# Copies of the turned source tiles placed behind the first norm, two scores taken ahead of the divisions, and unread matmuls in one self attention

## What was changed

Three edits. ScalarE's prologue takes the squares and the norm of batch 0 before the five copies of turned sources, and TensorE waits for these copies only ahead of the first self attention; two unread matmuls go away there, and four others are written to bank 2 in place of bank 0. In the cross attention of batch 0 VectorE takes score 2 before the division of group 2, and scores 3 and 4 before the division of group 3, so that three scores are left behind the divisions in place of five. The self attention of batch 1 gets ten unread matmuls, in six places.

```diff
@@ ScalarE, prologue
+                first_squares(0)
+                first_norm_T(0)
                 for m in range(AHEAD):
                     act.wait_ge(srcTA_ps, m + 1)
                     nc.scalar.activation(srcT_ahead[m][:].rearrange("p t c -> p (t c)"), ps[AHEAD_BANKS[m]],
                                          ACT.Copy).then_inc(srcTA_ok, 1)
-                first_squares(0)
-                first_norm_T(0)
                 self_attention(0, tail=False)
@@ TensorE, fill() of self_attention
+                        if loaded and not rest:
+                            if where == "maxima":
+                                keep_clock(6, 2)
+                            if (where, g) in (("turned", 0), ("first pair", 0)):
+                                keep_clock(6, 1)
+                            if g in (2, 3) and where == "second pair":
+                                keep_clock(FILL, 3 if g == 2 else 1)
+                            if (where, g) == ("turned", 3) or where == "last values":
+                                keep_clock(FILL, 1)
@@ TensorE, prologue
                 turn(X_BANK, X, X1T_ps)
-                pe.wait_ge(srcTA_ok, AHEAD)
-                keep_clock(0, 2)
                 pe.wait_ge(X1T_ok, 1)
...
                 v_.then_inc(qkv_ps, 1)
-                keep_clock(0, 4)
+                keep_clock(X_BANK, 4)
+                pe.wait_ge(srcTA_ok, AHEAD)
                 self_attention(0, tail=False, rest=False)
@@ VectorE, cross_attention
-                    scores_of(n + 1, 1)
+                    early = 0 if rest else 1
+                    for i in range(1, 2 + early):
+                        scores_of(n + 1, i)
                     divide(b, 1, 2)
-                    scores_of(n + 1, 2)
+                    for i in range(2 + early, 3 + 2 * early):
+                        scores_of(n + 1, i)
                     clear(1)
                     divide(b, 1, 3)
...
                     bias_of_update(b)
-                    for i in range(3, 6):
+                    for i in range(3 + 2 * early, 6):
                         scores_of(n + 1, i)
```

## The program it belongs to

```python
# end of the first layer: 8 filtered versions of x per batch, o is (B, C, 8, L)
scores = jnp.einsum('bl,bckl->bck', q, o)
x = jnp.einsum('bck,bckl->bcl', jax.nn.softmax(scores, axis=-1), o)
# second layer; B = 16, 256 tokens of 256 values, 16 heads of 16
t = rmsnorm(tokens, attn_norm_w) * (1.0 + 0.1 * jnp.tanh(scale))[:, None, :] + shift[:, None, :]
q, k, v = jnp.split(t @ qkv_w.T + qkv_b, 3, axis=-1)
q, k = apply_rope(split_heads(q)), apply_rope(split_heads(k))
tokens = tokens + merge_heads(masked_attn(q, k, split_heads(v), valid)) @ out_w.T + out_b
query, src = rmsnorm(tokens, sq_norm_w), rmsnorm(seq_tokens, s_norm_w)
attended = merge_heads(masked_attn(query @ wq.T + bq, src @ wk.T + bk, src @ wv.T + bv, svalid)) @ mha_out_w.T
gate = jax.nn.sigmoid(jnp.concatenate([tokens, update], axis=-1) @ gate_w.T + gate_b)
tokens = tokens + gate * update
h = rmsnorm(tokens, ffn_norm_w); g, val = jnp.split(h @ gu_w.T + gu_b, 2, axis=-1)
return tokens + jax.nn.silu(g) * val @ down_w.T + down_b
```

## Where the time went without the edit

| | before |
|---|---|
| time, median of 3 runs | 1631.78 us (1629.95 to 1633.54) |
| profiled execution, its own time | 1635.79 us |
| its span | 1634.0 us |
| PE busy | 1552.0 us (95%) |
| DVE busy | 1192.2 us (73%) |
| ACT busy | 856.3 us (52%) |
| POOL busy | 289.7 us (18%) |
| mean granted clock of TensorE | 0.987 |

### Profiler output for the unedited kernel

One profiled execution on the slowest core, in us unless ns is written; L12 is line 12 of the kernel. 1 busy time (PEld: TensorE's weight loads), 2 busy tenths in 40 slices (PEclk: granted clock), 3 DMA queues, 4 the chain that ended last, 5 costly groups with the idle time before them and its releaser, 6 DMA issues.

```text
span 1634.0 us, 34249 instructions
## 1 busy us (share of the span) xinstructions
PE 1552.0 (95%) x12212; PEld 1096.9 (67%) x12212; DVE 1192.2 (73%) x2885; ACT 856.3 (52%) x1622; POOL 289.7 (18%) x468
## 2 busy tenths in 40 slices
PE   7999998999999999999999999999999999999988
PEld 6677665666676666676666666666666666666666
DVE  6799976776777777776767676777676767777753
ACT  5788864445454545554545454545454454545442
POOL 4678843101010101010101010101010101000000
PEclk9999999998999999999999999999999999999999
DMA  8344433411020202020101010101010102010100
GB/s 282 143 185 190 183 154 126 131 56 58 25 72 17 77 10 77 12 63 11 59 10 55 12 51 16 51 16 51 14 54 6 61 6 61 6 61 6 61 1 13
DMA packets 43242, 103.96 MB, mean 64 GB/s; under 512 B 5248, under 2 KB 22304, under 8 KB 42944
## 3 DMA queue, kind: packets, MB, share of 16 engines
q1 hardware_dynamic: 40672, 96.09, 17.2%
q0 software_dynamic: 2176, 7.22, 1.2%
q10 hardware_dynamic: 352, 0.09, 0.0%
HBM read 61.55 MB, written 41.84 MB: 63 GB/s over the span
## 4 chain that ended last, share of the span: by engine, by line
issue 66%; PE 9%; POOL 5%; DVE 2%; ACT 2%; DMA 0%; POOLq 0%; SPq 0%; ACTq 0%; DVEq 0%
PE bank L1390 2%; PE bank L1370 2%; PE bank L1465 1%; POOL tok2b L1096 1%; POOL tok0b L1049 1%; POOL rstd L1084 1%; ACT Pt L1179 1%; PE bank L1363 0%; PE bank L1485 0%; DMA rope_sin<-in_t_sin 0%; PE bank L1445 0%; POOL mse L1042 0%; DVE QS L1937 0%; PE bank L1385 0%; POOL rstd L1044 0%
## 5 line engine op out<-in xcount | busy, mean ns | idle before, releaser
L1179 ACT ACTIVATE Pt<-bank 128x1024 f32<-128x1024 f32 x256 | 262.1, 1024 | 233.0 <-PE bank L1390 233.0
L1390 PE MATMUL bank<-QKT 32*128 32x256 f32 x2048 | 293.9, 404 | 25.0 <-ACT Pt L1179 3.7
L1390 PEld LDWEIGHTS bank<-QKT 32*128 32x128 f32 x2048 | 177.1, 186 | 145.7 <-ACT Pt L1179 68.1
L1385 PE MATMUL bank<-QKT 32*128 32x256 f32 x2048 | 271.1, 402 | 2.7 <-ACT QKT L1167 2.7
L1465 PE MATMUL bank<-X3T,w_gu 128*128 128x256 f32 x1024 | 252.6, 386 | 0.8 <-ACT X3T L1232 0.7
L1465 PEld LDWEIGHTS bank<-X3T,w_gu 128*128 128x128 f32 x1024 | 187.5, 192 | 29.0 <-DVE VP L1895 4.6
L1937 DVE TENSOR_REDUCE QS<-bank 128x4 f32<-128x1024 f32 x128 | 155.1, 1223 | 57.6 <-PE bank L1385 56.0
L1937 DVE TENSOR_REDUCE QX<-bank 128x4 f32<-128x1024 f32 x128 | 153.8, 1221 | 45.4 <-PE bank L1385 44.6
L1385 PEld LDWEIGHTS bank<-QKT 32*128 32x128 f32 x2048 | 166.1, 185 | 15.9 <-issue 7.6
L1084 POOL TENSOR_TENSOR rstd<-mse,mhalf 128x1 f32<-128x1 f32 x32 | 18.9, 607 | 878.9 <-DVE mse L2011 878.9
L1172 ACT ACTIVATE QKT<-bank 128x256 f32<-128x256 f32 x128 | 49.1, 384 | 226.8 <-PE bank L1413 226.8
(11 more groups left out here) (310 smaller groups left out, 2741.9 us busy)
## 6 DMA issues: line engine op xcount, KB each, us to landing
o<-stored SPq DMA_DIRECT2D x68, 512.0 KB, 3.3
stored<-o SPq DMA_DIRECT2D x64, 512.0 KB, 2.6
src<-in_fside SPq DMA_DIRECT2D x17, 256.0 KB, 2.7
X<-in_x SPq DMA_DIRECT2D x16, 256.0 KB, 6.3
images<-hid SPq DMA_DIRECT2D x5, 799.0 KB, 4.4
out_dram<-res SPq DMA_DIRECT2D x15, 256.0 KB, 2.2
KX<-images SPq DMA_DIRECT2D x5, 512.0 KB, 3.5
qrow<-in_cond SPq DMA_DIRECT2D x17, 128.0 KB, 3.3
```

Of the source, the lines that this page charges most:

```text
L1179: nc.scalar.activation(Pt[:, g % 2, 2 * pair:2 * pair + 2].rearrange("p j t c -> p (j t c)"), psum[:, 4 * 512:6 * 512], ACT.Exp).then_inc( ...
L1385: return nc.tensor.matmul(ps[j][:, qt * C:(qt + 1) * C], QKT[j * HP:(j + 1) * HP, g, qt * P:(qt + 1) * P], QKT[j * HP:(j + 1) * HP, g, C:2 ...
L1390: return nc.tensor.matmul(ps[4 + j % 2][:, kt * C:(kt + 1) * C], QKT[j * HP:(j + 1) * HP, g, C + kt * P:C + (kt + 1) * P], QKT[j * HP:(j + ...
```

## Forecast, written ahead of the run

TensorE waiting in turn for GpSimd, VectorE and ScalarE in the prologue and the attentions of batches 0 and 1 was taken as the bound; 0.8 + 1.4 + 2.0 + 3.4 = 7.6 us, taken as 7, gives 1625 us, range 1621 to 1629.5.

## Timing with the edit

Change in run time: -0.31%.

The changed kernel takes 1625.70 us (median of 9 executions, 1623.44 to 1629.52) against 1631.92 us (median of 9, 1627.15 to 1633.54). The ratio is 0.9969 with a 95% interval of 0.9955 to 0.9983: faster by 0.31%, which is 5.1 us, with 2.8 to 7.3 us inside the interval. The two medians are 6.2 us apart.

The account below looks back on a forecast made before the run.

Parts of the forecast that it names:

- The scores taken ahead: Cross attention of batch 0: scores 3 and 4, 0.7 us each, leave the tail, so the maxima begin 1.4 us earlier.
- The clock: Self attention of batch 1: clock stays up in two places where it fell to 0.50, saving about 2.0 and 3.4 us.
- the shorter wait and the unread matmuls: Self attention of batch 1: together, at about 0.43 us per unread matmul, all in waits, expected to keep the clock up.
- the 0.8 us: Prologue: squares of batch 0 end about 2.4 us earlier, only 0.9 us come off, some 0.8 us left after the clock falls.
- The first half of that term: Prologue: GpSimd's power for the sources runs ahead of batch 0's mean, so only 0.9 of about 2.4 us come off.
- The second half: Prologue: TensorE's clock falls here as before, which leaves some 0.8 us of the 0.9 us.
- The rival: Clock falls anyway, ten unread matmuls at 0.86 us each delay the maxima's turns: about 1636 us; slower by over 0.2%: 0.04.

## Review

### Why the prediction was right, and where it was not

**The main cause.** The kernel is faster mainly because TensorE keeps its full clock through the self attention of batch 1. In three traces of the kernel before, the stretch from the last bias work of cross attention 0 to the border of batch 1 took 47.3, 43.7 and 43.3 us (mean 44.8), with 17, 7 and 7 us of it at half the clock; in both traces of the whole change it took 39.8 with none. Of these 4.9 us, 1.4 are VectorE work off the path and 3.5 the clock (44.8 less the 41.2 us of the kernel before with the unread matmuls alone, which lost no clock there). All four traces of kernels with neither the moved scores nor the unread matmuls dipped in this attention, and one of the six with either. The measured gain is 5.1 us by the ratio of the times, with 2.8 to 7.3 allowed, and 6.2 by the medians; the 1.3 us by which the medians exceed 4.9 were not traced to anything and may be executions whose clock fell elsewhere. All executions point the same way, though their mean clock counts every part of the kernel: it was 0.9916 in 25 executions of the kernel before and 0.9947 in nine of the changed one, which at the fitted 1.07 us for each 0.001 is 3.3 of the 5.9 us between the mean times; 2.6 us (give or take 0.5) are left at equal clock.

**The scores taken ahead: right.** The prediction gave 1.4 us, by two scores of 0.7 us each that fit into VectorE's waits ahead of two divisions. The maxima came 2.54 us behind the last bias work with this move alone, and 3.91 us in the kernel before: 1.4 us, and with the clock up the whole stretch shortens by the same (41.23 to 39.8).

**The clock: the mechanism right, its size too large by treating one execution as all.** The prediction read two dips (times at half the clock) in one trace of the kernel before, one behind a wait of 2.49 us and one in a thin stretch, and took 2.0 + 3.4 us off for them. In the pair of first traces that is what happened: 7.98 to 5.69 and 11.80 to 8.11 us, 2.3 + 3.7. But the same program in two more executions had only one dip each, in different places, and gave 2.4 and 2.1 us over the full-clock 41.2. The mean over three traces is 3.5 us in place of 5.4. The page "TensorE: Matmul & The Clock Gate" of the Trainium skill, section "What's actually happening", says that the gate watches activity on a schedule of its own that does not restart with the kernel, so that the point of change varies; by that, which of several thin places is caught changes from execution to execution, and the three traces of the kernel before agree (dips in both places, the second alone, the first alone).

**That the unread matmuls are what holds the clock: not shown.** The prediction credited the shorter wait and the unread matmuls together. With the unread matmuls taken out of the whole change the clock held in both traces (39.77 us in the stretch, each time) and the kernel took 1628.4 us; with them alone it held too, and took 1627.3; with the moved scores alone it dipped once, for 3.4 us, and the kernel took 1628.2; with all three edits it held in both traces, and the kernel took 1625.7. The intervals of these overlap (ratios 0.9980, 0.9969, 0.9982 and 0.9969, each to about 0.0015 or 0.0019). So the clock held in two of three traces with the moved scores and no unread matmuls, and in the one with the unread matmuls alone. The ratios of the two alone would give 0.9951 together where 0.9969 was measured, but at this noise they could still add up. What the unread matmuls bring on top of the moved scores and the prologue stays open: nothing in this stretch by the traces, 1.8 us by the ratios, 2.7 by the medians. That they cost nothing held: the stretch took 39.83 us with them and 39.77 without.

**The prologue: the 0.8 us failed.** The first half of that term held: GpSimd's power for the five sources is ahead of the norm of batch 0, so that the 2.4 us saved on ScalarE shrink to 0.9. From the tokens' last addition to the scaling it took 4.0 us as a mean of five traces with this edit, and 4.9 of five without. The second half failed. It was that the clock falls here as before, at nearly the same cost (0.1 us more). From the scaling to the turn of heads it took 10.3 us in three of five traces without the edit, at the full clock, and 11.4 and 12.4 us in the others; in all five with it, 11.5 to 12.2, with the projection at half the clock for part of its time (7.0 to 7.9 us where 5.4 is the full-clock figure). The means are 10.9 and 11.9 us, so the 0.9 us gained is lost again: 15.8 us in all without the edit, 15.9 with it. The edit took two unread matmuls out of this place, and TensorE's idle time ahead of the projection rose from 0.5 us or less to 1.1 to 1.3 us in the traces. That this is why the clock fell each time was not tried, and five of five against two of five could still be chance. The medians agree that the edit brings nothing: 1628.2 us with the scores alone, 1628.4 with scores and prologue. At equal mean clock the second is 0.8 to 0.9 us ahead of the first by the same fit (1.7 against 0.9 us below the kernel before, each give or take 0.5), which would suit a gain that the clock takes back.

**The sum.** The terms were 0.8 + 1.4 + 2.0 + 3.4 = 7.6 us, taken as 7; the traces, by their means, support 0 + 1.4 + 3.5 = 4.9. That 1625 came so close to 1625.7 is in part luck: the terms were 2.7 us too large in sum, and 1.3 us that nothing here explains, with the rounding of 7.6 to 7, made up for most of it. The rival, a clock that falls all the same and makes the unread matmuls cost an estimated 0.86 us each, did not occur in self attention 1 in any of the three traces that have them.

### What to carry to other kernels

A clock dip read from one trace is one draw: take two or three traces of the unchanged kernel before pricing its removal, and price it at their mean. Where an engine's wait holds work that is needed later, move such work into it before adding matmuls that nothing reads: here that saved its own 1.4 us in each trace, and it may keep the clock up as well. And when work is moved off one engine ahead of a waiting TensorE, look at what the wait does to TensorE's clock, or the saved time may pay for a slower projection.

### What the runs showed of the hardware

The kernel before, unchanged, took 1625.96 to 1637.70 us in 25 executions, 0.7% apart. In nine executions of the changed kernel the time goes with the mean granted clock, about 1 us for each 0.001: 1623.4 to 1625.0 us at 0.997, 1625.5 to 1627.1 at 0.993 to 0.995, 1629.5 at 0.991. The kernel before took 1635.8 us at 0.987, 1632.4 at 0.990 and 1629.7 at 0.992.

The last part shows it with no edit near: from the border of batch 1 to the end took 1235.5 us in the two executions whose clock in 1550 to 1620 us was 0.90, 1233.7 to 1233.9 in the two at 0.93, 1232.3 to 1232.8 in the three at 0.95 and 1231.3 to 1231.4 in the three at 0.98, whatever the edit. Here is that row for one execution of the kernel before, at 0.90, and for the first of the whole change, at 0.98:

```profile
1550.00:1620.00 70.00, 61.84 (x398) 45.70 (x397) 27.80 (x60) 26.48 (x52) 4.03 (x5) 0.90 0.01 5
```

```profile
1550.00:1620.00 70.00, 60.41 (x399) 44.45 (x397) 26.93 (x59) 25.74 (x49) 2.44 (x3) 0.98 0.02 6
```

So 4 us of the difference between two traces can lie in a part that both programs run alike, and a pair of traces should be lined up part by part before its spans are compared.
